# A transformer block with a top-k router: the router taken apart by image, one half in retrieval and one in the feed-forward, whose ScalarE makes the base rows

## What was changed

The router's block is gone, and its steps are functions that the engines of other stages call, for one image at a time (33 columns of tiles, class tile included, in place of 66).

- Image 0 is routed in retrieval, between the steps of image 1's tiles (steps 36 to 63 of 68): VectorE's jobs stand at the end of a step, TensorE's between two groups of matmuls, and GpSimd gathers units 0 and 1 there. For this the second half of retrieval is unrolled.
- Image 1 is routed in feed-forward units 0 to 2, at the places that `JOBS` lists; the feed-forward is unrolled. TensorE's sums go to the bank of the transposes.
- The candidates of a round are constants, and the digit found is taken off with the counts of one instruction (`accum_out`), so a round has fewer VectorE instructions.
- The marks of an image's rows (`at_row`) are made by 33 instructions of 128 elements in place of one of 4,224.
- ScalarE makes two base rows behind each hidden chunk of units 0 to 3, image 0's in units 0 and 1; SyncE stores them in groups of four. Unit 0's scatter waits for image 0's stores alone, unit 4's for image 1's.

The core of the diff (steps of the router whose arithmetic stays are left out):

```diff
+        FOUND = TPB + LAGS
+        ROUND_FROM = FOUND + 4
+        TIES, PLACES = ROUND_FROM + 2 * ROUNDS + 1, ROUND_FROM + 2 * ROUNDS + 2
+        ROWS, SPOTS = PLACES + 2, PLACES + 5
+        def order(eng, step, extra=None):
...
+            for s in range(2 * LAGS):
+                step(1, 0, s, NPAIR, 0, s % 4)
+            with eng.Fori(2 * LAGS // 4, TPB // 4) as r:
+                for i in range(4):
+                    step(1, 0, r * 4 + i, NPAIR, 0, i)
+            for s in range(TPB, NPAIR + LAGS):
+                step(1, 0, s, NPAIR, 1 if s < NPAIR else B, s % 4)
+                if extra:
+                    extra(s)
...
+                def extra(s):
+                    if LOW_FROM <= s < LOW_FROM + SPLIT_STEPS:
+                        split(s - LOW_FROM)
+                    if s == ROWS:
+                        route_marks(nc, pool, g, f)
+                    if s == SPOTS:
+                        gather(nc, pool, g, f, g["f_h"], 0)
+                    if s == SPOTS + 2:
+                        gather(nc, pool, g, f, g["f_h"], 1)
...
+                job = route_tensor(nc, pe, g, f, g["bank"][7])
+                def route(s):
+                    r = (s - ROUND_FROM) // 2 - 1
+                    if 0 <= r < ROUNDS and (s - ROUND_FROM) % 2 == 0:
+                        job["count"](r)
+                    if s == TIES:
+                        job["ties"]()
+                    if s == PLACES:
+                        job["ranks"]()
+                    if s == SPOTS:
+                        job["spots"]()
...
+                find = route_vector(nc, dve, g, f, g["bank"][7])
+                def extra(s):
+                    r, odd = divmod(s - ROUND_FROM, 2)
+                    if s == FOUND:
+                        dve.wait_ge(moments_done, 1 + TPB)
+                        find["moments"]()
+                    if s == FOUND + 2:
+                        find["weights"]()
+                    if s == FOUND + 3:
+                        find["keys"]()
+                    if s >= ROUND_FROM and r < ROUNDS:
+                        if not odd and r:
+                            find["narrow"](r - 1)
+                        if not odd:
+                            find["compare"](r)
+                        else:
+                            find["count"](r)
+                            if r + 1 < ROUNDS:
+                                find["digit"](r + 1)
+                    if s == ROUND_FROM + 2 * ROUNDS:
+                        find["narrow"](ROUNDS - 1)
+                        find["threshold"]()
+                    if s == TIES:
+                        find["ties"]()
+                    if s == PLACES:
+                        find["ranks"]()
+                    if s == PLACES + 1:
+                        find["places"]()
+                    if ROWS <= s < ROWS + 3:
+                        find["rows"](s - ROWS)
+                    if s == SPOTS:
+                        find["spots"]()
+                order(dve, step, extra)
 FH = 4 * DIM
 FC = FH // P
-DIGIT, ROUNDS = 4, 8
-RADIX = 2 ** DIGIT
...
-            @block.scalar
-            def _(act):
-                act.wait_ge(var_ready, 1)
-                nc.scalar.activation(var[:, :], var[:, :], ACT.Sqrt).then_inc(std_ready, 1)
-                def add(u, tiles):
-                    for i in range(tiles):
-                        t = u * UNIT + i
-                        tile = h[:, bass.ds(t * DIM, DIM)]
-                        n = nc.scalar.activation(tile, tile, ACT.Identity, bias=shift_n[:, bass.ds(t, 1)], scale=scale_n[:, bass.ds(t, 1)])
-                    n.then_inc(base_ready, 1)
-                act.wait_ge(shift_ready, 1)
-                act.wait_ge(g["rows_stored"], 16 * ROW_STORES)
-                with act.Fori(0, NUNIT) as u:
-                    add(u, UNIT)
-                add(NUNIT, 1)
...
+    def moments():
+        V.tensor_tensor(f["mean"], view[:, :, 1], view[:, :, 4], ALU.add)
+        V.tensor_tensor(f["dif"], view[:, :, 1], view[:, :, 4], ALU.subtract)
+        done(V.tensor_tensor(f["var"], view[:, :, 2], view[:, :, 5], ALU.add))
+        V.tensor_scalar(f["mean"], f["mean"], 0.5, None, ALU.mult)
+        V.tensor_tensor(f["dif"], f["dif"], f["dif"], ALU.mult)
+        done(V.tensor_scalar(f["var"], f["var"], 1.0 / DIM, EPS, ALU.mult, ALU.add))
+        V.scalar_tensor_tensor(out=f["var"], in0=f["dif"], scalar=0.25, in1=f["var"], op0=ALU.mult, op1=ALU.add).then_inc(f["var_ready"], 1)
+        V.memset(f["w"][:, 0:1], -3.4e38)
+        if b == 0:
+            V.tensor_copy(g["iota_b"], place_c[:, C_IOTA:C_IOTA + P])
+    def weights():
+        dve.wait_ge(f["std_ready"], 1)
+        done(V.reciprocal(f["rstd"], f["var"]))
+        V.scalar_tensor_tensor(out=f["shift"], in0=f["mean"], scalar=-1.0, in1=f["rstd"], op0=ALU.mult, op1=ALU.mult)
+        V.tensor_scalar(f["scale"], f["rstd"], 1.0, None, ALU.add).then_inc(f["shift_ready"], 1)
+        done(V.tensor_tensor(tok_w, tok_w, f["rstd"], ALU.mult))
+        V.tensor_scalar(f["w"][:, 1:COLS], tok_w[:, 1:COLS], wr[:, DIM:DIM + 1], None, ALU.add)
+        done(V.tensor_scalar(f["w"][0:1, 0:1], tok_w[0:1, 0:1], wr[0:1, DIM:DIM + 1], None, ALU.add))
+    def keys():
+        bits = f["w"].bitcast(I32)
+        done(V.tensor_scalar(f["sign"], bits, 31, -2 ** 31, ALU.arith_shift_right, ALU.bitwise_or))
+        done(V.tensor_tensor(f["key"], bits, f["sign"], ALU.bitwise_xor))
+        digit(0)
+    def digit(r):
+        done(V.tensor_scalar(f["key_digit"], f["key"], DIGIT * (ROUNDS - 1 - r), RADIX - 1, ALU.arith_shift_right, ALU.bitwise_and))
+        done(V.tensor_scalar(d[:, r], f["key_digit"], unit_of(r), None, ALU.mult))
+    def now(r):
+        return x[:, r % 2] if r else d[:, 0]
+    def compare(r):
+        cand = place_c[:, C_CAND + r * NCAND:C_CAND + (r + 1) * NCAND]
+        done(V.tensor_tensor(ge, now(r).unsqueeze(1).to_broadcast([P, NCAND, COLS]), cand.unsqueeze(2).to_broadcast([P, NCAND, COLS]), ALU.is_ge))
+    def count_up(r):
+        V.tensor_reduce(f["cnt"], ge, AX_X, ALU.add).then_inc(f["sums_wanted"], 1)
+    def narrow(r):
+        dve.wait_ge(f["sums_ready"], r + 1)
+        done(V.scalar_tensor_tensor(out=f["over"], in0=ps[:, 0:NCAND], scalar=float(ROUTED), in1=place_c[:, C_UNIT + r:C_UNIT + r + 1].to_broadcast([P, NCAND]),
+                                    op0=ALU.is_ge, op1=ALU.mult, accum_out=f["taken"][:, r:r + 1]))
+        if r + 1 < ROUNDS:
+            V.scalar_tensor_tensor(out=x[:, (r + 1) % 2], in0=now(r), scalar=f["taken"][:, r:r + 1], in1=d[:, r + 1],
+                                   op0=ALU.subtract, op1=ALU.add).then_inc(f["sums_read"], 1)
+            dve.wait_ge(f["sums_read"], r + 1)
...
+    def rows(part):
+        third = COLS // 3
+        for c in range(part * third, (part + 1) * third):
+            n = V.tensor_scalar(at_row[:, c, :], g["iota_b"], f["row_of"][:, c:c + 1], None, ALU.is_equal)
+        n.then_inc(f["rows_ready"], 1)
...
+def add_base(nc, act, g, f, i):
+    if i % UNIT == 0:
+        act.wait_ge(f["shift_ready"], 1)
+        act.wait_ge(g["rows_stored"][f["b"]], stores(f["b"]))
+    t, c = (CLS, 0) if i == TPB else (f["b"] * TPB + i, 1 + i)
+    tile = g["h"][:, t * DIM:(t + 1) * DIM]
+    nc.scalar.activation(tile, tile, ACT.Identity, bias=f["shift"][:, c:c + 1], scale=f["scale"][:, c:c + 1]).then_inc(f["base_ready"], 1)
+def store_base(nc, sp, g, rows, b, i):
+    f, h = g["route"][b], g["h"]
+    if i == GROUPS:
+        sp.wait_ge(f["base_ready"], TPB + 1)
+        for k in range(B):
+            sp.dma_start(rows[k * SEQ:k * SEQ + 1, :], h[0:1, CLS * DIM:NT * DIM]).then_inc(g["base_stored"][b], 16)
+    else:
+        sp.wait_ge(f["base_ready"], (i + 1) * UNIT)
+        sp.dma_start(rows[b * SEQ + 1 + i * UTOK:b * SEQ + 1 + (i + 1) * UTOK, :].rearrange("(i p) d -> p i d", p=P),
+                     h[:, (b * TPB + i * UNIT) * DIM:(b * TPB + (i + 1) * UNIT) * DIM].rearrange("p (i d) -> p i d", d=DIM)).then_inc(g["base_stored"][b], 16)
+def gather(nc, pool, g, f, hc, u):
+    if u % (PACK // UNIT) == 0:
+        pool.wait_ge(f["spots_ready"], 1)
+        pool.wait_ge(g["rows_stored"][f["b"]], stores(f["b"]))
+    rows = g["rows"][0:(f["b"] + 1) * SEQ, :]
+    for i in range(UNIT):
+        nc.gpsimd.indirect_dma_start(hc[:, u % 2, i, :], None, rows, bass.IndirectOffsetOnAxis(ap=g["idx"][:, u * UNIT + i:u * UNIT + i + 1], axis=0),
+                                     bounds_check=g["last_row"], oob_is_err=False).then_inc(g["gathered"][u % 2], 16)
...
+        JOBS = {(0, 3): 0, (0, 5): 1, (0, 7): 2, (0, HALF_WAY): 3, (1, 1): 4, (1, 3): 5, (1, 5): 6, (1, 7): 7, (1, HALF_WAY): 8, (2, 1): 9, (2, 7): 10}
...
+            @block.sync
+            def _(sp):
+                for i in range(GROUPS + 1):
+                    store_base(nc, sp, g, rows, 0, i)
+                for i in range(GROUPS):
+                    store_base(nc, sp, g, rows, 1, i)
...
```

(157 more changed lines are left out.)

325 lines of the change are left out of this document (108 added, 217 removed).

## The computation

```
h = h + _L0_attn_ref(_layernorm(h), ...)            # retrieval; h is (2, 4097, 256)
x = _layernorm(h)
weights = (x @ wr + br)[..., 0]                     # one score per token
_, idx = top_k(weights, 2048);  sel_idx = idx[:, :2047]
sel = take_along_axis(x, sel_idx)
y = gelu(sel @ w1 + b1) @ w2 + b2                   # 256 -> 1024 -> 256
y = y * w_sel
out = h + (zeros.at[sel_idx].set(y) + x)            # "base row" of a token: h + layernorm(h)
```

## Where the time went without the edit

| | |
|---|---|
| median of 3 executions | 1118.15 us (1117.36 to 1119.8) |
| the profiled execution | 1120.51 us, span 1118.7 us |
| TensorE busy | 991.1 us, 89% |
| VectorE busy | 744.3 us, 67% |
| ScalarE busy | 628.4 us, 56% |
| GpSimd busy | 476.2 us, 43% |
| mean granted clock of TensorE | 0.938 |

### Its profile

The page is one execution under the profiler, slowest core; times in us unless marked ns, Lnnn a source line. Parts: engine busy times, 40 slices in busy tenths (PEclk is TensorE's granted clock), DMA queues, the critical chain, the costliest instruction groups (busy, mean ns, idle before and its releaser), DMA issues. The chain is left out here.

```text
span 1118.7 us, 30329 instructions
## 1 busy us (share of the span) xinstructions
PE 991.1 (89%) x10635; PEld 872.7 (78%) x10635; DVE 744.3 (67%) x2039; ACT 628.4 (56%) x1570; POOL 476.2 (43%) x838
## 2 busy tenths in 40 slices
PE   6899999999769999999999499999991139999996
PEld 5778888888559999999999378888870129999995
DVE  5989999999717766666665636656668845565542
ACT  5657777777534444555454545555658226676552
POOL 4668888888752222322222034444630042323311
PEclk9989999999989999999999679999995559999998
DMA  7101010010000000000000001122116211111100
GB/s 206 35 26 31 28 33 28 28 33 8 2 1 1 1 0 0 0 0 0 0 1 1 9 9 50 37 81 89 57 38 219 101 54 34 46 39 43 42 29 19
DMA packets 44219, 40.84 MB, mean 37 GB/s; under 512 B 4948, under 2 KB 41464, under 8 KB 44152
## 3 DMA queue, kind: packets, MB, share of 16 engines
q1 hardware_dynamic: 41080, 31.57, 8.8%
q0 software_dynamic: 3072, 8.39, 2.3%
HBM read 18.97 MB, written 20.98 MB: 36 GB/s over the span
## 5 line engine op out<-in xcount | busy, mean ns | idle before, releaser
L734 ACT ACTIVATE hid<-bank,enc_b 128x256 f32<-128x256 f32 (+1 forms) x231 | 109.2, 473 | 59.8 <-PE bank L80 59.8
L78 PE MATMUL bank<-xn_t,enc_w 128*128 128x256 f32 (+1 forms) x462 | 133.4, 289 | 1.5 <-DVE xn_t L617 1.5
L80 PE MATMUL bank<-xn_t,enc_w 128*128 128x256 f32 (+1 forms) x462 | 129.6, 281 | 0.0
L79 PE MATMUL bank<-xn_t,enc_w 128*128 128x256 f32 (+1 forms) x462 | 129.5, 280 | 0.0
L404 POOL TENSOR_TENSOR V<-V 128x512 f32<-128x512 f32 x64 | 82.8, 1293 | 60.1 <-DVE V L325 55.6
L695 POOL TENSOR_TENSOR e_agg<-e_agg,eps 128x2 f32<-128x2 f32 (+1 forms) x33 | 9.1, 276 | 199.9 <-DVE e_agg L602 199.9
L78 PEld LDWEIGHTS bank<-xn_t,enc_w 128*128 128x128 f32 x462 | 88.1, 191 | 7.4 <-issue 5.5
L447 ACT ACTIVATE V<-bank 64x128 f32<-64x128 f32 x256 | 69.5, 272 | 43.1 <-PE bank L284 36.0
L80 PEld LDWEIGHTS bank<-xn_t,enc_w 128*128 128x128 f32 x462 | 88.2, 191 | 0.0
L79 PEld LDWEIGHTS bank<-xn_t,enc_w 128*128 128x128 f32 x462 | 88.0, 190 | 0.0
L1476 POOL DMA_INDIRECT out<-f_res,idx x32 | 31.8, 994 | 131.2 <-DVE f_res L1550 126.3
(11 more groups left out here) (328 smaller groups left out, 3304.0 us busy)
## 6 DMA issues: line engine op xcount, KB each, us to landing
V<-in_x_t SPq DMA_DIRECT2D x64, 128.0 KB, 2.2
rows<-h SPq DMA_DIRECT2D x16, 512.0 KB
out<-h SPq DMA_DIRECT2D x16, 512.0 KB
ffn_raw<-in_ffn_w SPq DMA_DIRECT2D x2, 1024.0 KB, 7.9
th<-in_enc_w SPq DMA_DIRECT2D x1, 896.0 KB, 5.9
V<-in_qkv_w SPq DMA_DIRECT2D x3, 256.0 KB, 4.0
f_h<-rows,idx POOLq DMA_INDIRECT x32, 2.8
out<-f_res,idx POOLq DMA_INDIRECT x32, 2.4
```

What stands on the lines that cost most here:

```text
L78: nc.tensor.matmul(out, lhs[HI], rhs[HI], start=start, stop=False)
L79: nc.tensor.matmul(out, lhs[HI], rhs[LO], start=False, stop=False)
L80: return nc.tensor.matmul(out, lhs[LO], rhs[HI], start=False, stop=stop)
L734: nc.scalar.activation(hid[:, c, 0:n], ring[c % RING][:, 0:n], ACT.Gelu, bias=b1[:, c:c + 1]).then_inc(gelu_done, 1)
```

## A guess before measuring

From 837 to 916 us VectorE's serial router leaves TensorE nearly idle; in feed-forward TensorE sets the pace. 1118 - 70 + 8 + 10 + 16 + 6 = 1088; predicted 1087 us, between 1069 and 1103.

## On the chip

The edit saved 0.52% of the run time.

The changed kernel took 1112.57 us (median of six, 1109.4 to 1113.52) against 1117.54 us for the kernel before beside it: a ratio of 0.9948, 95% interval 0.9932 to 0.9964. It is faster, but by 5 us of the 30 that were forecast, and outside the range of 1069 to 1103. The profiled execution of the changed kernel took 1113.52 us with a span of 1111.7, and a mean granted clock of 0.955 (0.938 before).

What follows compares the result with a forecast made beforehand.

Steps and rivals of the forecast that it cites:

- the stage leaves the path: From 837 to 907.5 us, router and first gathers move under retrieval and feed-forward units 0 to 2: about 70 us less.
- the normalising: Normalising, transposing and splitting from 907.5 to 915.8 us, after the first gathers land: these eight us stay.
- some 8 us: In retrieval, eleven router jobs on busy TensorE and VectorE's round trips beside them add some 8 us over 32 steps.
- 10 + 16 + 6 = 32: Feed-forward growth: 10 us for unit 0's wait, 16 for base rows in units 1 to 3, 6 for the scatter's wait.
- the sum of 1088: Whole kernel: 1118 - 70 + 8 + 10 + 16 + 6 = 1088 us.
- the wait of the scatter: Unit 0's scatter waits for image 0's base stores late in unit 1, delaying unit 2's base rows and Gelus: 6 us.
- 2.2 us a chunk: Hidden half of the feed-forward: two base rows of 0.49 us per chunk bring ScalarE to 2.2 us per chunk.
- 5 us more for each of units 1 to 3: Feed-forward units 1 to 3: ScalarE's base rows lengthen each by about 5 us, 16 together.
- 3 and 0.87 as hidden: Feed-forward units: the output half's first quarter hides 3 us of ScalarE's added time, the transposes another 0.87.
- 10 us more from VectorE's work ahead of unit 1's statistics: Unit 0: image 1's moments, weights, keys and first comparison precede unit 1's statistics, needed before ScalarE's first Gelu: 10 us.
- The slower side: 18 router jobs each stall TensorE several us, then half clock through the first four units: about 1130 us, chance 0.04.

## Looking back

### Why the forecast missed: right losses, three of them sized or placed wrongly

**The main cause of the outcome.** The change took the idle router stage away and gave nearly all of it back, because the work that it moved lengthened the stages under which it was put. TensorE's first transposes of the feed-forward came 47.7 us sooner, of about 70 us that the idle stage and the first gathers had taken; the search put into retrieval kept the other 22. Then the feed-forward grew from 207.3 to 248.0 us: one gather queued behind a waiting scatter made up 7 of these 41 us, VectorE's search and ScalarE's base rows together 19. What was left is 5 us. With image 0's search alone left out of retrieval the kernel took 1092.9 us in place of 1112.6. With image 1's search out, the base rows cut to one column and one gather moved ahead, it took 1084.7.

**Right: the stage leaves the path.** The forecast was that about 70 us (retrieval's end at 837 to the landing of the first gathers at 907.5) leave the path. Before, TensorE had nothing but the router's sums to do from 838.1 to the first transposes at 911.4, 73 us; it now stands for 9.7 us there, for the landing of the first gathers and for the normalising, which the forecast had kept.

**The step that failed first: "some 8 us" for the search inside retrieval.** The forecast priced TensorE's router jobs and VectorE's round trips there at 8 us together. They cost 22: with the search left out of retrieval the first transposes came 22.2 us sooner. Retrieval's last VectorE instruction ended at 855.1 us, against 839.2 before and 837.0 with the search left out, and the first statistics followed 4.8 us later in place of 0.7, as the gathers issued behind the search were still landing. These 14 us too few, and 9 in the feed-forward (it grew by 41 where 10 + 16 + 6 = 32 were forecast), are nearly all of the 25 by which the sum of 1088 missed.

The timelines show two parts of it. The first is the eight rounds of compare and count, and it is small. Before, a step of retrieval took 2.8 us, and VectorE idled for 1.07 of them, read from the timeline of the kernel before (the idle time stands in brackets):

```profile
792.53 0.48 DVE L1178 SCALAR_TENSOR_TENSOR h<-bank,ln_rstd,h 128x256 f32 x1 [0.89 <-PE bank L1109]
...
794.09 0.29 DVE L1168 TENSOR_TENSOR masked<-bank,const 128x128 f32<-128x128 f32 x1 [0.18 <-PE bank L1095]
...
795.36 0.48 DVE L1178 SCALAR_TENSOR_TENSOR h<-bank,ln_rstd,h 128x256 f32 x1 [0.89 <-PE bank L1109]
```

The changed kernel's timeline has these jobs at the end of two such steps:

```profile
794.34 0.48 DVE L1225 SCALAR_TENSOR_TENSOR h<-bank,ln_rstd,h 128x256 f32<-128x256 f32 x1 [0.43 <-PE bank L1150]
...
795.75 0.68 DVE L1377 TENSOR_TENSOR r_ge<-th 128x495 f32<-128x495 f32 x1
...
797.32 0.45 DVE L1225 SCALAR_TENSOR_TENSOR h<-bank,ln_rstd,h 128x256 f32<-128x256 f32 x1
...
798.20 0.65 DVE L1381 TENSOR_REDUCE th<-r_ge 128x15 f32<-128x495 f32 x1
...
800.57 0.48 DVE L1225 SCALAR_TENSOR_TENSOR h<-bank,ln_rstd,h 128x256 f32<-128x256 f32 x1 [0.43 <-PE bank L1150]
```

A comparison with its short instructions costs VectorE 1.2 us, a count with the next digit 1.0, about as much as its idle time. Steps now alternate between 2.98 and 3.25 us: the fifteen from 766.2 to 813.0 took 46.8 us where 42.4 would do. Not all of these 4.4 us are VectorE's. From TensorE's matmuls L1101 to its next step, before:

```profile
793.89 0.38 PE L1101 MATMUL bank<-const,y 128*128 128x128 f32 x2
...
794.98 0.27 PE L1070 MATMUL bank<-const,kq 128*128 128x128 f32 x1
```

The same stretch in the changed kernel (L1140):

```profile
798.99 0.38 PE L1140 MATMUL bank<-const,y 128*128 128x128 f32 x2
799.20 0.29 PE L1465 MATMUL bank<-th,const 128*128 128x15 f32 x2
...
800.30 0.27 PE L1109 MATMUL bank<-const,kq 128*128 128x128 f32 x1
```

With the two matmuls of a count (L1465) that stretch takes 1.31 us in place of 1.09, so 0.22 of every two steps are TensorE's own. GpSimd has a share too. Its copy that starts beside VectorE's comparison takes 0.69 us and ends with it; the same copy a step later takes 0.23:

```profile
795.81 0.69 POOL L1065 COPY kq<-post 128x32 f32<-128x32 f32 x1
...
799.00 0.23 POOL L1065 COPY kq<-post 128x32 f32<-128x32 f32 x1
```

It is so in each of the last seven rounds in retrieval, and TensorE's next step starts with what GpSimd makes behind that copy. No run took this apart.

The second part is the jobs behind the rounds, and it is most of the cost: from 813.0 to 847.5 eight steps took 34.5 us where 22.6 would do. There one engine's job waits for another's inside a step. TensorE stood 1.17 us for the tie counts, 0.96 and 1.33 for a mask of retrieval that VectorE makes behind router jobs, 0.85 for the row marks, and 2.65 for GpSimd. GpSimd had itself waited for VectorE's tile marks and then spent 2.13 us on its own job, ahead of the work that retrieval needs from it:

```profile
827.58 2.13 POOL L1491 TENSOR_TENSOR r_found<-r_in_tile,th 128x528 bf16<-128x528 f32 x2 [3.19 <-DVE r_in_tile L1431]
```

TensorE's wait for that work:

```profile
830.90 0.33 PE L1109 MATMUL bank<-const,kq 128*128 128x128 f32 x1 [2.65 <-POOL kq L1069]
```

That step took 7.38 us, and behind it TensorE ran from 831.0 to 834.5 at a granted clock of 0.53, its lower level (1.2 GHz), after a stretch at 1.00. The five waits are 7.0 of the 11.9 us. So the rounds would have fitted into the forecast's 8 us; these chains and the late gathers did not.

**The second step that failed: the wait of the scatter, right wait, wrong victim.** The forecast had unit 0's scatter wait for image 0's base stores and hold back ScalarE's base rows of unit 2, for 6 us. That wait is there (8.0 us on ScalarE). But GpSimd issues in order, and the gather of unit 3 stood behind the scatter. So VectorE waited 10.6 us for unit 3's rows with its statistics ahead of the combines and tie marks of unit 1, and TensorE waited 6.2 us for the tie marks. The changed kernel's windows show it:

```profile
935.00:940.00 5.00, 3.41 (x23) 2.78 (x21) 0.00 (x0) 3.23 (x5) 3.01 (x3) 1.00 0.35 106
940.00:945.00 5.00, 0.37 (x2) 0.37 (x2) 4.36 (x19) 1.90 (x3) 1.66 (x2) 0.55 0.08 28
945.00:950.00 5.00, 5.00 (x15) 4.03 (x15) 3.35 (x13) 2.90 (x6) 3.55 (x5) 0.50 0.22 79
```

VectorE does nothing from 935 to 940, TensorE nearly nothing from 940 to 945, and from 945 to 950 it works at a granted clock of 0.50, which is 1.2 GHz, after a stretch at 2.4. Unit 2 took 41.0 us against 23.7, where the forecast had about 35. Moving that one gather ahead of the scatter gave 9.0 us back, more than the change itself had gained.

**Right in size: ScalarE's base rows.** The forecast was 2.2 us a chunk and 5 us more for each of units 1 to 3. With the gather moved ahead and no search beside the base rows, ScalarE took 2.07 us a chunk without standing from one chunk to the next, and units 1 and 3 took 29.2 us each against 23.7. Here is luck as well: the forecast's own terms do not give 5. Of 17.5 - 10.9 = 6.6 us it counted 3 and 0.87 as hidden, and that leaves 2.8; 5.4 were measured. It also put the base rows at nothing in unit 4, which took 2.2 us longer with them. In the changed kernel itself, where all loads stand together, units 1 and 3 grew by 6.1 and 3.2 us. The Trainium skill, page "ScalarE: Activation LUTs", section "What ACT_TABLE_LOAD costs", gives 280 ns + 0.833 N ns for an ACTIVATE with one pointer operand, 93 ns for another, and 93 ns of overlap: an estimate of 586 ns for a base row of 256 and 493 ns from one to the next. The trace agrees: 585 ns mean and 32.0 / 65 = 0.49 us. By the same formula a row of one column would follow the last after an estimated 281 ns. The trace agrees there too. In the kernel with rows of one column and no search a chunk took 1.65 us with two of them; whole rows leave 2.07 - 2 x 0.49 = 1.09 for the rest of a chunk, so each took (1.65 - 1.09) / 2 = 0.28 us.

**Right for the wrong share: unit 0.** The forecast was 10 us more from VectorE's work ahead of unit 1's statistics. Unit 0 grew by 11.6. With image 1's search out it took 23.5 us in place of 29.6, so about 6 are the search's; the other 5 are not, and ScalarE's base rows of unit 0, which the forecast priced at nothing, have a share in them (with base rows of one column and the gather ahead as well, unit 0 took 21.4 us, against 18.1 before).

**What the sum could not show.** The forecast added a term for each load. In units 0 to 2 ScalarE's base rows and VectorE's search lie beside each other on the same chunks, and the runs read as if the later of the two set the pace: with the gather moved ahead, each alone was worth 6.1 us of the feed-forward, and the second of them 13.1. Of the 41 us by which the feed-forward grew in the profiled executions, 7 are the order on GpSimd (9 by the medians of the whole times), 19 these two together. The last 14 were not taken apart; in them are the 0.28 us that a row of one column still costs, ScalarE's 8.6 us wait for the scatter, and 0.3 us in each later unit (24.06 against 23.74), whose cause was not tried.

**The slower side.** The forecast's way to a slower kernel was that each job stalls TensorE for several us and that it then runs at half clock through the first four units. Part of it came. From 882 to 995 us the changed kernel's granted clock stood at 0.50 to 0.57 in five stretches, some 27 us in all, where the kernel before had 1.00 from 921.5 to 1112; with the search out, the base rows thin and the gather ahead, two stretches of 3.4 us were left. So the falls came with the stalls, but not at each job, and what they cost apart from the stalls is not shown. The mean granted clock still rose, from 0.938 to 0.955, as the idle stage with its clock of 0.5 was gone.

### What to carry to other kernels

When work is moved under a stage that one engine bounds, take from the timeline, for each engine that the work lands on, its idle time in one period of that stage, and compare it with the work added per period. Work that fits is cheap: with 1.07 us free on VectorE and 1.0 to 1.2 added, a step of retrieval grew by 0.15 and 0.42 us. Then follow the jobs that pass from one engine to the next, because every engine works in order: eight steps with such chains took 12 us longer. Follow every new wait down the queue that it stands in, and ask what is issued behind it: one gather behind a scatter cost 9 us, and issuing it first gave that back. Two added loads on different engines in the same stretch hide each other, so neither is priced by taking it out alone; take both out as well.

### What the runs showed of the hardware

- Marking the rows of one image by 33 instructions of 128 bf16 elements cost VectorE 5.6 us in the feed-forward and 7.2 us in retrieval, 0.17 and 0.22 us each. In retrieval the two groups of eleven with GpSimd busy beside them took 2.80 and 2.54 us, the third, with GpSimd idle, 1.87, as in the feed-forward (1.88). The old form, one instruction of 4,224 elements with float32 input, had taken 4.55 us, 0.14 us per 128 elements. An activation cut from 256 columns to one fell only from 0.49 to 0.28 us.
- VectorE and GpSimd lengthen each other's instructions without either showing idle time. A GpSimd copy of 128x32 took 0.69 us beside VectorE's comparison of 128x495 and 0.21 to 0.23 elsewhere. A VectorE cast of 128x33 (L1423) took 0.65 us beside a GpSimd instruction of 0.73 us, and 0.18 in the feed-forward with no such instruction beside it.
- The Trainium skill, page "VectorE: DVE Perf Modes", section "The TRN2 errata — SBUF-src ops pay a fixed extra latency per instruction", has VectorE and ScalarE pay a fixed cost per instruction that reads SBUF. The trace agrees for ScalarE with the 0.28 us that a row of one column still takes; for VectorE the runs changed number format and length together, so they do not isolate it.
